# Ternary weight split between VectorE and GpSimd, and other places for scores and bias row

## The diff under test

Chunks 1, 2 and 3 of the ternary weight are made by GpSimd in three passes each (compare, compare, subtract), with the value bias's tile as scratch; GpSimd then spreads the value bias into that tile. VectorE makes the other five chunks in one stretch, right after the scale. The scores of window 0 come one key job later than before, so that a projection stands between a key job and the scores that read it, and the scale's product is moved up. The loads of `bo` and of the first three residual tiles are issued before step 0. The bias row's product stands at the end of step 0; the out-product of tile 0 stays in step 1.

```diff
@@ -192,7 +192,11 @@
         def bias_forms():
             q.need("vector", "bias")
             q.do("vector", lambda e: e.tensor_scalar_mul(bq8[:, :], bias[:, 0:8], 0.125), "bq8")
-            q.do("vector", lambda e: e.tensor_copy(
+
+        def value_bias():
+
+            q.need("gpsimd", "bias", ("ternk", 3))
+            q.do("gpsimd", lambda e: e.tensor_copy(
                 bvb[:, :].rearrange("p (c n) -> p c n", c=8, n=128),
                 bias[:, 16:24][:, :, None].broadcast_to([128, 8, 128])), "bvb")
 
@@ -450,7 +454,7 @@
         def f_proj(t):
             b = out_block(t)
             acc = p_out(t)
-            q.need("tensor", "wft", *[("xnt", b, r) for r in (t, t + 1)])
+            q.need("tensor", ("ternk", 0), ("ternk", 3), *[("xnt", b, r) for r in (t, t + 1)])
             if t == NO - 1:
                 q.need("tensor", ("sadd", NW - 1, 1))
             elif t >= 1:
@@ -516,10 +520,12 @@
                     w_b["wft"][:, k * H:(k + 1) * H], wf32[k], AF.Abs, accum_out=wab[:, k:k + 1]),
                     ("wabs", k))
 
-        def wf_scale():
+        def wf_sum():
             q.need("vector", *[("wabs", k) for k in range(8)])
             q.do("vector", lambda e: e.tensor_reduce(
                 wab[:, 8:9], wab[:, 0:8], AX.X, ALU.add), "wsum")
+
+        def wf_scale():
             q.need("tensor", "wsum", t_last[7])
             q.do("tensor", lambda e: e.matmul(
                 p_f[:, 0:1], ones[:, :], wab[:, 8:9], start=True, stop=True), "wtot")
@@ -533,18 +539,36 @@
             q.do("vector", lambda e: e.tensor_scalar_mul(wab[:, 10:11], wab[:, 9:10], 0.5))
             q.do("vector", lambda e: e.tensor_scalar_mul(wab[:, 11:12], wab[:, 9:10], -0.5), "wthr")
 
-        def wf_tern(j, k):
-            up = w_b["wft"][:, k * H:(k + 1) * H]
-            dn = brow[:, 512 * (j % 2):512 * (j % 2) + 512].bitcast(BF16)
+        def wf_tern(k, after, scratch):
+
             q.need("vector", "wthr")
-            if j >= 2:
-                q.need("vector", ("tern", j - 2))
+            if after is not None:
+                q.need("vector", after)
             q.do("vector", lambda e: e.tensor_scalar(
-                dn, wf32[k], wab[:, 10:11], None, ALU.is_gt), ("wup", k))
+                scratch, wf32[k], wab[:, 10:11], None, ALU.is_gt), ("wup", k))
             q.need("vector", ("wup", k))
             q.do("vector", lambda e: e.scalar_tensor_tensor(
-                up, wf32[k], wab[:, 11:12], dn, ALU.is_lt, ALU.subtract), ("tern", j))
-            q.point["wft"] = q.point[("ternk", k)] = q.point[("tern", j)]
+                w_b["wft"][:, k * H:(k + 1) * H], wf32[k], wab[:, 11:12], scratch,
+                ALU.is_lt, ALU.subtract), ("ternk", k))
+
+        def terns_vector(ks):
+            for n, k in enumerate(ks):
+                wf_tern(k, ("ternk", ks[n - 2]) if n >= 2 else None,
+                        brow[:, 512 * (n % 2):512 * (n % 2) + 512].bitcast(BF16))
+
+        def terns_gpsimd(ks):
+            q.need("gpsimd", "wthr")
+            for n, k in enumerate(ks):
+                up, dn = w_b["wft"][:, k * H:(k + 1) * H], bvb[:, :]
+                if n >= 1:
+                    q.need("gpsimd", ("ternk", ks[n - 1]))
+                q.do("gpsimd", lambda e, k=k, dn=dn: e.tensor_scalar(
+                    dn, wf32[k], wab[:, 10:11], None, ALU.is_gt), ("wup", k))
+                q.do("gpsimd", lambda e, k=k, up=up: e.tensor_scalar(
+                    up, wf32[k], wab[:, 11:12], None, ALU.is_lt), ("wdn", k))
+                q.need("gpsimd", ("wup", k), ("wdn", k))
+                q.do("gpsimd", lambda e, up=up, dn=dn: e.tensor_tensor(
+                    up, up, dn, ALU.subtract), ("ternk", k))
 
         def bias_half(jh):
             n, bank = next_bank()
@@ -559,10 +583,6 @@
                 brow[:, 512 * jh:512 * jh + 512], bank, brow[:, 512 * jh:512 * jh + 512],
                 ALU.add), ("pev", n))
             q.point["brow"] = q.point[("pev", n)]
-
-        def bias_row():
-            bias_half(0)
-            bias_half(1)
 
 
         x_load(0)
@@ -620,32 +640,28 @@
             wf_abs(k, "vector")
         for c in range(4):
             k_job(0, c, "scalar")
+        wf_sum()
+        k_job(1, 0, "scalar")
         scores(0, 0)
         mask_max(0, 0)
-        for c in range(3):
+        k_job(1, 1, "scalar")
+        wf_scale()
+        terns_gpsimd((1, 2, 3))
+        value_bias()
+        terns_vector((6, 7, 4, 5, 0))
+        stats(8)
+        for c in range(2, 4):
             k_job(1, c, "scalar")
-        wf_scale()
-        terns = list(enumerate((6, 7, 4, 5, 0, 1, 2, 3)))
-
-        def some_terns(lo, hi):
-            for j, k in terns[lo:hi]:
-                wf_tern(j, k)
-
-        some_terns(0, 2)
-        stats(8)
-        some_terns(2, 4)
-        k_job(1, 3, "scalar")
         for c in range(4, 8):
             exps(0, 0, range(2 * c - 8, 2 * c - 6))
             k_job(0, c, "scalar")
         rstd(8)
+        weights(0, 0)
+        k_job(1, 4, "scalar")
         scores(0, 1)
         mask_max(0, 1)
-        weights(0, 0)
-        some_terns(4, 6)
-        for c in range(4, 6):
-            k_job(1, c, "scalar")
-            exps(0, 1, range(4 * c - 16, 4 * c - 12))
+        k_job(1, 5, "scalar")
+        exps(0, 1)
         weights(0, 1)
         v_job(0, 0)
         v_evict(0, 0)
@@ -654,6 +670,11 @@
         k_job(1, 6, "scalar")
         e_transpose(0, 0)
         e_transpose(0, 1)
+
+        q.need("sync", ("ternk", 0))
+        q.dma("sync", "bo", lambda e: e.dma_start(brow[:, :], bo_h[:, :]), "bo")
+        for k in range(3):
+            xr_load(k)
 
 
         def stats_of_step(s):
@@ -725,8 +746,6 @@
                 e_transpose(n, 0)
             if t is not None:
                 f_proj(t)
-            if s == 0:
-                some_terns(6, 8)
             if n < NW:
                 exps(n, 1, range(4))
             att_v(s, 1)
@@ -739,12 +758,9 @@
                 weights(n, 1)
                 e_transpose(n, 1)
             if s == 0:
-                q.need("sync", "wft")
-                q.dma("sync", "bo", lambda e: e.dma_start(brow[:, :], bo_h[:, :]), "bo")
-                for k in range(3):
-                    xr_load(k)
+                bias_half(0)
+                bias_half(1)
             if t == 0:
-                bias_row()
                 xr_bias(0)
             if t is not None:
                 o_proj(t)
```

## What the kernel has to compute

```python
xn = _layernorm(x, axis=-1)                      # x: (2, 16384, 1024) f32
q, k, v = xn @ w_q + b_q, xn @ w_k + b_k, xn @ w_v + b_v      # 16 heads of 64
idx = jnp.arange(s)[:, None] + offsets[None, :]  # a window of 7 tokens
scores = jnp.einsum('bhsd,bhskd->bhsk', q, k_win) * SCALE
attn = jax.nn.softmax(jnp.where(valid, scores, -jnp.inf), axis=-1)
att = jnp.einsum('bhsk,bhskd->bhsd', attn, v_win) @ w_o + b_o
scale = jnp.maximum(jnp.mean(jnp.abs(weight)), EPS)
w_ternary = jnp.clip(jnp.round(weight / scale), -1.0, 1.0)
ffn = jnp.einsum('bsi,oi->bso', xn, w_ternary * scale)
return x + att + ffn
```

## Baseline

| | |
|---|---|
| time | 679.12 us, median of 3 (678.44 to 680.46) |
| profiled execution | 678.97 us; span of its slowest core 677.1 us |
| spans of the 8 cores | 671.6 to 677.1 us |
| TensorE busy (PE) | 629.9 us, 93% of the span |
| VectorE (DVE) / ScalarE (ACT) / GpSimd (POOL) busy | 434.5 / 374.4 / 88.1 us |
| TensorE busy at 160 to 400 us | 235.88 of 240 us, granted clock 1.00 |
| TensorE busy at 96 to 104 us | 4.51 of 8 us, granted clock 0.85 |
| TensorE busy at 104 to 112 us | 5.44 of 8 us, granted clock 0.58 |
| DMA share at 88 to 96 / 96 to 104 us | 1.09 / 0.54 |

### Profiler output for the unedited kernel

The page is one execution under the profiler, slowest core; times in us unless marked ns, Lnnn a source line. Parts: engine busy times, 40 slices in busy tenths (PEclk is TensorE's granted clock), DMA queues, the critical chain, the costliest instruction groups (busy, mean ns, idle before and its releaser), DMA issues.

```text
span 677.1 us, 11621 instructions; the slowest of 8 cores (671.6 to 677.1 us)
## 1 busy us (share of the span) xinstructions
PE 629.9 (93%) x3827; PEld 296.8 (44%) x3890; DVE 434.5 (64%) x534; ACT 374.4 (55%) x1418; POOL 88.1 (13%) x52
## 2 busy tenths in 40 slices
PE   1889986999999999999999999999899999999997
PEld 1344433444444444444444444444344444455543
DVE  6335888777666666666756676666666755566663
ACT  3453665555565545556555655555556555566573
POOL 1203000421111110111111111001011111111110
PEclk9989987999999999999999999999799999999999
DMA  8999997686554655556542665564453433334523
GB/s 192 206 207 283 154 154 164 161 204 140 126 139 127 156 141 139 124 114 131 134 103 84 146 136 141 140 154 112 89 114 86 100 82 94 92 97 106 146 78 93
DMA packets 129946, 91.17 MB, mean 135 GB/s; under 512 B 107872, under 2 KB 116192, under 8 KB 129888
## 3 DMA queue, kind: packets, MB, share of 16 engines
q1 hardware_dynamic: 121440, 82.05, 48.4%
q0 software_dynamic: 8448, 8.39, 8.9%
HBM read 55.82 MB, written 16.78 MB: 107 GB/s over the span
## 4 chain that ended last, share of the span: by engine, by line
PE 85%; DMA 5%; issue 3%; DVE 3%; ACT 3%; POOL 0%; DVEq 0%; ACTq 0%; SPq 0%; POOLq 0%
PE p_p L310 17%; PE p_p L335 16%; PE p_p L292 15%; PE p_f L460 15%; PE p_f L476 14%; PE p_s L363 3%; PE p_a L423 3%; DMA wq_b<-wq 3%; ACT sm L393 2%; DMA et<-en 1%; DVE sm L378 1%; DMA x<-x 1%; DVE en L406 1%; PE p_s L460 1%; PE p_p L553 1%
## 5 line engine op out<-in xcount | busy, mean ns | idle before, releaser
L393 ACT ACTIVATE sm<-sm,nmx 122x128 f32<-122x128 f32 x544 | 210.6, 392 | 15.7 <-DVE nmx L385 15.7
L489 POOL TENSOR_TENSOR xr<-xr,brow 128x1024 f32<-128x1024 f32 x32 | 75.4, 2360 | 507.7 <-DMA xr<-x 452.5
L292 PE MATMUL p_p<-xnt,wq_b 128*128 128x488 bf16 (+1 forms) x576 | 126.2, 367 | 4.0 <-ACT xnt L270 3.7
L310 PE MATMUL p_p<-xnt,wk_b 128*128 128x494 bf16 (+1 forms) x576 | 123.1, 360 | 0.0
L335 PE MATMUL p_p<-wv_b,xnt 128*128 128x512 bf16 x513 | 117.4, 381 | 4.9 <-issue 4.8
L300 ACT ACTIVATE qt<-p_p,bq 128x488 bf16<-128x488 f32 (+1 forms) x72 | 46.1, 640 | 135.6 <-PE p_p L292 135.5
L460 PE MATMUL p_f<-wft_b,xnt 128*128 128x512 bf16 x494 | 114.1, 385 | 0.5 <-DVE xr L494 0.4
L476 PE MATMUL p_f<-wo_b,att 128*128 128x512 bf16 x468 | 107.0, 379 | 5.5 <-issue 4.3
L378 DVE TENSOR_TENSOR sm<-p_s,mk_sb 122x1024 f32<-122x1024 f32 x68 | 82.9, 1219 | 34.1 <-PE p_s L363 34.1
L393 ACT ACTIVATION_READ_ACCUMULATOR sm<-sm,nmx 122x1 f32 x544 | 104.4, 192 | 0.0
L348 ACT CAST v<-p_p 128x512 bf16<-128x512 f32 x68 | 39.0, 576 | 103.1 <-PE p_p L335 103.1
(11 more groups left out here) (62 smaller groups left out, 277.4 us busy)
## 6 DMA issues: line engine op xcount, KB each, us to landing
xr<-x SPq DMA_DIRECT2D x32, 512.0 KB, 5.5
x<-x SPq DMA_DIRECT2D x31, 512.0 KB, 5.5
out<-xr SPq DMA_DIRECT2D x31, 512.0 KB, 3.4
wq_b<-wq POOLq DMA_DIRECT2D x4, 512.0 KB, 13.9
wk_b<-wk POOLq DMA_DIRECT2D x4, 512.0 KB, 15.5
xr<-wft SPq DMA_DIRECT2D x4, 512.0 KB, 11.4
wv_b<-wv POOLq DMA_DIRECT2D x4, 512.0 KB, 15.9
wo_b<-wo POOLq DMA_DIRECT2D x4, 512.0 KB, 25.7
```

The source lines that it names most:

```text
L292: q.do("tensor", lambda e, k=k: e.matmul(bank[:, 0:m], w_b["wq"][:, k * H + 128 * c:k * H + 128 * c + 128], rows_of(b, k, BQ * b + 3, m), ...
L310: q.do("tensor", lambda e, k=k: e.matmul(bank[:, 0:m], w_b["wk"][:, k * H + 128 * c:k * H + 128 * c + 128], rows_of(b, k, BQ * b, m), star ...
L393: q.do("scalar", lambda e, h=h: e.activation(sm[hf][0:TQ, KW * h:KW * h + KW], sm[hf][0:TQ, KW * h:KW * h + KW], AF.Exp, bias=nmx[hf][0:TQ ...
L489: q.do("gpsimd", lambda e: e.tensor_tensor(xr[t % NR][:, :], xr[t % NR][:, :], brow[:, :], ALU.add), ("xrb", t))
```

## Timing with the edit

About level: a run takes 0.42% more time than it did.

The changed kernel takes 682.42 us (median of 6, 681.25 to 682.98) against 679.42 us before (6 runs): ratio 1.0042, interval 1.0029 to 1.0055. The forecast was 673.2 us. The profiled execution took 682.98 us; the span of its slowest core is 680.8 us, those of all cores 675.7 to 680.8 us.

What follows compares the result with a forecast made beforehand. The prediction took TensorE to set the pace at about 60 to 120 us, and its savings to reach the end. Savings of 0.9, 3.6 and about 1.5 us made 6 us, from 679.42 to 673.2 us, range 669.5 to 678.

Steps and rivals of the forecast that it cites:

- The step that failed: VectorE ahead of step 1's softmax weights: two ternary chunks leave the chain, 4.1 us of VectorE, about 2 us of its end.
- The slower way that was named: GpSimd's compares take about 4 us each beside VectorE, bias product waits until about 109 us, kernel takes 686 us; slower 0.09.
- The bias product, 3.6 us: TensorE in step 1: the bias product goes into the gap before the second scores and is gone at 113.92, saving 3.6 us.
- 0.9 us at the second scores of window 2: Second pass of step 1's scores starts near 105.7 instead of 106.56, with two bias evictions ahead of the mask add: 0.9 us.
- 1.5 us from the clock: Projection behind step 1's second scores: the clock falls less, saving about 1.5 us of the 2.1 us lost to it.

## Review

### Why the forecast of a gain was wrong

The main cause: GpSimd's three passes over each of three chunks run beside VectorE's own ternary passes and lengthen them, and VectorE's block stands ahead of everything that TensorE needs next. Five chunks took 16.1 us in place of 10.3. The statistics behind the block held ScalarE, and with it the key eviction for which TensorE stood 5.50 us; the mask add of window 0's second half came at 86.43 us. TensorE's matmuls behind that wait then ran at a granted clock of 0.50 (86 to 91 us), which is 1.2 GHz in place of 2.4. With GpSimd's passes cut to 8 of 1024 columns, the other columns left at zero and the rest of the order kept, the block took 10.3 us, the mask add came at 80.05 us, and the kernel took 675.6 us: 6.8 us less than the changed kernel, 0.5% less than before. The zeros gained nothing further on: from window 3 to the end it took 557.1 us, the changed kernel 555.9. So the passes turned a gain of 3.6 us (0.9948) into a loss of 3.0 us (1.0042).

- **The step that failed.** The forecast took 4.1 us of ternary passes off VectorE's path and priced GpSimd's passes only by when they end. It left the durations of what stayed on VectorE as they were, so the longer passes, 5.8 us over five chunks, stood in its sum at nothing. In the changed kernel four of VectorE's five compares took 1.28 to 1.61 us for 0.75, and three of its five two-tensor passes 1.94 to 2.96 us for 1.28. The mask add, which reads PSUM, stayed at 1.21 us beside a GpSimd compare, the statistics at 1.28 us for two. The Trainium skill, "SBUF — State Buffer", section "Who interferes with whom", says that the two engines share one pair of SBUF ports, that VectorE instructions with two SBUF inputs or in a two-port mode contend for it, and that the loser is blocked for the whole of the other's instruction. The trace agrees in part: the passes that grew are the two-input ones and the compares (that these run in a two-port mode, no view shows). The block for a whole instruction isn't what every row shows: a two-input pass that began at 68.06 us was through at 70.00, while GpSimd's compare is recorded from 67.26 to 70.66, and those at 79.16 and 82.07 us kept their 1.28 us beside GpSimd's compares (spans of GpSimd are rough). So the lengthening is shown, and each of the ten passes took the same time on all eight cores within 0.02 us, but what decides its size stays open.
- **The slower way that was named.** It took GpSimd's compares at 4 us beside VectorE, and the bias product waiting for them. They took 2.85 to 3.63 us, and the spread of the value bias ended at 96.3 us where the forecast had about 92; the bias product, at 100.24 us behind other work, didn't wait. The right pair of engines was suspected, but only in one direction: the cost came back through VectorE.
- **What the order has to do with it.** With three of the five chunks moved behind the mask add the kernel took 678.49 us, so a part of the loss is in the place of the block. With only ScalarE's small step moved behind the exponentials, so that the key eviction came in time, it took 682.36 us: the wait that TensorE showed was for the last link of a chain, and the next link was as late.
- **The bias product, 3.6 us.** The forecast expected this from moving it into a gap of TensorE one step earlier. That is borne out: with it put back into step 1 the kernel took 685.41 us, 3.0 us more than the changed kernel by the medians and 3.5 us by the ratios to the kernel before.
- **0.9 us at the second scores of window 2.** Wrong by itself. They were to start 0.9 us earlier. The forecast counted the bias evictions only as time ahead of the mask add; they also hold a PSUM bank that the value projection in front of those scores wants, and it waited 2.91 us for it. With GpSimd's passes cut, it still waited 2.5 us, and the second scores came at 106.0 us against 105.6 before (from the medians of the cores): nothing gained there.
- **1.5 us from the clock.** A shorter gap was to leave TensorE's clock higher in the projection of tile 0 behind it. In the changed kernel this is nearly missing on the slowest core, where that projection took 5.31 us for 5.77 before (on four of the eight cores it ran at full speed, 3.63 us). With GpSimd's passes cut it ran so on all cores, so the term was there to be had, but on the slowest core the value projection ahead of it then took 3.08 us for eight matmuls in place of 1.90.
- **The rest of the sum.** Of the 6 us forecast, 3.6 are there without GpSimd's length. The value eviction, which stands behind eight undivided exponentials, costs TensorE about 2.2 us in that kernel; that this is due to the place of the exponentials is read from the trace and was not tried.

### What to carry to other kernels

When work moves from VectorE to GpSimd, price what stays on VectorE again: passes over SBUF that run beside GpSimd's took here up to 2.3 times as long (2.96 us for 1.28), some of them no longer at all, and no rule for the size came out of these runs. Put such passes where VectorE is off the path; passes that read PSUM beside GpSimd's kept their time here. When a new wait appears, follow it back over all its links before one link is moved: here the eviction that TensorE waited for was late only because VectorE was.

### What the hardware showed beyond that

A GpSimd zero writing of 2.72 us went with a VectorE normalisation of 4.65 us that takes 0.89 us in the changed kernel, and the cores reached their first scores 4.7 us later by the median; with the zeros written by VectorE elsewhere both were gone. The zero writing reads nothing, so a GpSimd pass that only writes can go with a held VectorE, too. How it holds it stays open: the normalisation began at 30.86 us, and 0.89 us would have been over before the recorded start of the zero writing at 32.24 (spans of GpSimd are rough). A compare of 128 x 1024 float32 took 2.85 to 3.63 us on GpSimd, more than its float32 add of two tensors (2.36 us) and some four times VectorE's 0.75 us. That isn't all contention: the compare at 89.20 us took 2.85 us while VectorE stood idle from 88.97 to 92.36.
